# First expert layer of a two-layer gated attention and expert kernel: two of four W2 chunks as three split matmuls, down products three units behind

## The chip, the cores and the metric

The kernel runs on one core of one Trainium2 chip. The metric is the device time of one execution in microseconds (us). Engines: TensorE (PE in the profile, its weight loads PEld), VectorE (DVE), ScalarE (ACT), GpSimd (POOL) and the DMA queue SyncE (SP).

## The reference

Activations are 2 x 512 tokens of width 128. Two layers, each a gated cross attention and a gated expert feed-forward. The change is in the first expert layer:

```python
x = x + tanh(g_xattn[0]) * _L0_xattn_ref(_layernorm(x), ctx_1024, ...)
x = x + tanh(g_ffn[0]) * _L0_ffn_ref(_layernorm(x), W1, b1, W2, b2, Wr, br)
x = x + tanh(g_xattn[1]) * _L1_xattn_ref(_layernorm(x), ctx_1024, ...)
x = x + tanh(g_ffn[1]) * _L1_ffn_ref(_layernorm(x), ...)

# _L0_ffn_ref: 8 experts, inner width 512, top 2 of the router by weight
h = gelu(einsum('td,edh->eth', xf, W1) + b1, approximate=False)
expert_out = einsum('eth,ehd->etd', h, W2) + b2
out = einsum('etd,te->td', expert_out, weights)
```

## The kernel before

All experts are computed for all tokens. A unit u of the first expert layer is one 128-wide chunk of the inner width of one expert for one batch of 512 tokens: u = 32 b + 4 e + c, so 64 units for 2 batches, 8 experts and 4 chunks. j = u // 4 counts expert-batches, 0 to 15.

Each engine has its own program, and they meet at semaphores. For unit u:

- `up(u)` (TensorE): W1 chunk times the tokens, as three reduced-precision (F32R) matmuls (`mm3`, lines 392 to 394): high x high, high x low, low x high. Weights and tokens were split into a high and a low part beforehand. It writes bank u%2 and waits for gelu of unit u-2.
- gelu (ScalarE, line 853): bank to `hf[u % 4]`; it waits until the down product of unit u-4 has read that buffer.
- `down(u)` (TensorE, line 632): W2 chunk times `hf`, one full-precision product (two instructions), summed over the four chunks of an expert in bank 2 + j%2. It is issued one unit behind: in iteration u of the loop TensorE does steps, `up(u+2)`, more steps, `down(u-1)`.
- `spread(j)` (TensorE, line 622): broadcasts expert-batch j's router weights over partitions, into the same bank 2 + j%2, ahead of its down products. In iteration u with u%4 = 3 it is the first thing, for j = u//4 + 1. ScalarE (`spread_in`, line 845) copies it to `wb` right behind the gelu of that unit. For j of 2 and more, `spread(j)` waits until `weigh(j-2)` has read the bank (`mult_done`).
- `weigh(j)` (VectorE, line 1146): bank 2 + j%2 times `wb`, into `prod`. It stands at u%4 = 2, ahead of the steps, in iteration 4j+6. `accumulate(j)` (GpSimd, line 338) adds `prod` to `accT`.

`PACE` places the other work (attention and router of the other batch, then of the next layer) by unit: a step at 6.5 runs in iteration 6, between the up and the down product on TensorE, and at the same place of the other engines' loops. Steps that the prediction speaks of: q_exp 6 (ScalarE) and q_norm 6.5 (VectorE), resid 17 and norm_r 18.5 in the first pass; back and resid_b 3, norm_x 6.5, scores and sub (softmax maxima and differences) 10.5 to 13, exp 14, turn_o 22 and evac_o 22.5, resid 23, norm_r 26 in the second. Units 32 to 63 are the second pass, where step 6.5 is unit 38. The rstd of a layernorm (`power`, line 310) is made on GpSimd between two VectorE steps.

Weights come through a ring of three raw buffers (`a_in`, `b_in`). ScalarE makes the high part (`high0` for W1, `high1` for the second layer), GpSimd the low part (`rest0`, `split1`), and SP loads the next expert when `conv0` or `conv1` says that the buffer is free. W2 stays in full precision in eight buffers `w2f`, loaded by eight transfers. The second layer's down weights already are split in two parts, `wd`, and its inner activations in `hhi` and `hlo`.

Of the kernel before, what the change touches and what calls it, by code (L numbers as in the profile page):

```python
# [13 lines left out]
P = 128  # L14
# [29 lines left out]
U0 = NE * CH0  # L44
U1 = (NE + 1) * CH1
NHF = 4
NH = 4
NRAW = 3

# [75 lines left out]
def build(nc, const, x, ctx, attn_w, cols, rows, tail_row, router_w, b2_twice, w1, w2, gate_up_w, down_w, out):  # L125
    with ExitStack() as stack:
        def sb(name, shape, dt=F32):
            return stack.enter_context(nc.sbuf_tensor(name, shape, dt))
# [10 lines left out]
        def K(name, n):  # L139
# [69 lines left out]
        wd = [[sb(f"wd_{p}{i}", [P, CH1 * C], F32R) for p in ("hi", "lo")] for i in range(NE + 1)]  # L209
        w2f = [sb(f"w2f{i}", [P, CH0, C]) for i in range(NE)]  # L210
        xhi = sb("xhi", [P, B, T], F32R)
# [11 lines left out]

        names = """const_in const2_in const3_in x0_in x1_in ctx_in raw0_in raw1_in w2_in vec_in row_in tail_in bias_part bias_set small_in spread_set
            wt_ps wt_done cx_ps cx_done kv_ps kmax_done kexp_done ksm_done v_done kc_ps kvt_done m2_ps m2_done
            k1_ps k1_done kb_done vsel_ps vsel_read vb_done
            veps_done rstd_done xn_done xnT_ps xnT_done q_ps qsub_done qexp_done mchain qsm_done qT_ps qT_done y_ps x_done
            split_hi split_lo lg_ps rsub_done rexp_done wfirst w_done wT_ps wT_done b2_ps acc_init
            conv0_hi conv0 up_done gelu_done down_done wb_ps wb_done mult_done accum_done
            back_ps qt_ps qt_done sc_ps sub_done p_done pt_ps pt_done pv_ps o_done oT_ps oT_done chain   # L230
# [5 lines left out]
        def loaded(i):  # L236

            return sum(16 if n < NE else 32 for n in range(i % NRAW, i + 1, NRAW))

# [27 lines left out]
        def _(sp):  # L267
# [8 lines left out]
            for i in range(NE + NE + 1):  # L276
                if i == 1:
                    sp.dma_start(wr_sb[:, :, :], router_w.rearrange("p (l e) -> p l e", l=2)).then_inc(s["small_in"], 16)
                    sp.dma_start(b2x2[:, :], b2_twice).then_inc(s["small_in"], 16)
                    sp.dma_start(cst[:, EARLY:], const[:, EARLY:KEPT]).then_inc(s["const2_in"], 16)  # L280
                    sp.dma_start(spread_raw, const[0:2 * NE, KEPT:]).then_inc(s["const3_in"], 16)
                if i == NRAW:
                    for e in range(NE):
                        sp.dma_start(w2f[e][:, :, :], w2[e].rearrange("(k p) d -> p k d", p=P)).then_inc(s["w2_in"], 16)
                if i >= NRAW:
                    p = i - NRAW
                    sp.wait_ge(s["conv0"] if p < NE else s["conv1"], p + 1 if p < NE else p - NE + 1)
# [17 lines left out]
        def _(pool):  # L305
# [6 lines left out]
            def rest0(e):  # L312

                pool.wait_ge(s["conv0_hi"], e + 1)
                pool.tensor_tensor(wa[e][1][:, :], a_in[e % NRAW][:, :], wa[e][0][:, :].bitcast(F32), ALU.subtract)\  # L315
                    .then_inc(s["conv0"], 1)

# [67 lines left out]
        def _(pe):  # L385
# [239 lines left out]
            def down(u):  # L625
                j, c = u // CH0, u % CH0
                if c == 0:
                    pe.wait_ge(s["wb_done"], j + 1)
                    if u < U0:
                        pe.wait_ge(s["w2_in"], 16 * NE)  # L630
                pe.wait_ge(s["gelu_done"], u + 1)
                pe.matmul(bank[2 + j % 2][:, :], w2f[j % NE][:, c, :], hf[u % NHF][:, :], start=c == 0, stop=c == CH0 - 1,  # L632
                          skip_group_check=True).then_inc(s["down_done"], 1)

            up(0)
            up(1)
            for u in range(2 * U0):
# [11 lines left out]
                steps(u // U0 + 1, u % U0 + 0.5, own)  # L649
                if u >= 1:  # L650
                    down(u - 1)

# [53 lines left out]
            gate_up(0)  # L706
            down(2 * U0 - 1)
            gate_up(1)
# [19 lines left out]
        def _(act):  # L728
# [4 lines left out]
            def high0(e):  # L733

                act.wait_ge(w_in[e % NRAW], loaded(e))
                act.copy(wa[e][0][:, :], a_in[e % NRAW][:, :]).then_inc(s["conv0_hi"], 1)  # L736

# [109 lines left out]
            for u in range(2 * U0):  # L847
# [3 lines left out]
                if u >= NHF:  # L851
                    act.wait_ge(s["down_done"], u - NHF + 1)
                act.activation(hf[u % NHF][:, :], bank[u % 2][:, :], ACT.Gelu, bias=bias).then_inc(s["gelu_done"], 1)  # L853
# [60 lines left out]
        def _(dve):  # L914
# [326 lines left out]
```

## Time and profile before

| | |
|---|---|
| median of 3 runs | 299.21 us (298.17 to 302.65) |
| profiled execution | 296.17 us, span 294.4 us |
| TensorE busy | 270.2 us (92%) |
| VectorE busy | 152.5 us (52%) |
| ScalarE busy | 153.7 us (52%) |
| GpSimd busy | 108.3 us (37%) |
| chain that ended last | TensorE 75%, VectorE 12%, ScalarE 5%, GpSimd 3% |
| line 632 (down product) in that chain | 18% of the span |

The span runs from the first to the last instruction. Busy times are sums over an engine's instructions; a matmul's recorded time holds its wait in the pipeline, so the spacing of starts says more than its length. The idle time of an engine costs something only where another one waits for it.

### The profile page before, as it was taken

How to read it: one execution, taken by the hardware profiler on the slowest of the kernel's cores; microseconds unless marked ns; L12 is line 12 of the kernel's file. 1: busy time of each engine (PE TensorE's matmuls, PEld its weight loads, DVE VectorE, ACT ScalarE, POOL GpSimd, SP SyncE). 2: the span in 40 equal slices, each digit the busy share in tenths (PEclk: the TensorE clock that was granted, in tenths of full speed). 3: DMA queues.
4: the chain of work that ended last, by engine and by line, in shares of the span. 5: the costliest groups of instructions: out<-in, count | busy, mean ns of one | idle time of the engine just before them, and what ended most of it. 6: DMA issues, size and time to landing. Idle time of an engine off the chain costs nothing.

```text
span 294.4 us, 3406 instructions
## 1 busy us (share of the span) xinstructions
PE 270.2 (92%) x1081; PEld 180.8 (61%) x1081; DVE 152.5 (52%) x402; ACT 153.7 (52%) x264; POOL 108.3 (37%) x96
## 2 busy tenths in 40 slices
PE   2988799999999899999999999688899979999994
PEld 1767566555656455565766556446678756777782
DVE  3598681640362204456111884758444886465643
ACT  3226056854254765547645465365655545556552
POOL 0305250151231013841341645745134614546440
PEclk9999999999999999999999999999999999999999
DMA  7962030110000000140110010000000000010001
GB/s 229 304 181 77 33 89 0 53 55 2 0 0 0 0 2 0 55 107 2 53 56 0 2 53 0 0 0 1 2 0 2 1 0 0 2 37 0 0 2 36
DMA packets 11772, 10.59 MB, mean 36 GB/s; under 512 B 907, under 2 KB 9177, under 8 KB 11755
## 3 DMA queue, kind: packets, MB, share of 16 engines
q1 hardware_dynamic: 11586, 10.29, 12.1%
q8 instruction: 9, 0.15, 0.2%
q10 hardware_dynamic: 169, 0.09, 0.1%
q14 instruction: 8, 0.07, 0.1%
HBM read 9.85 MB, written 0.52 MB: 35 GB/s over the span
## 4 chain that ended last, share of the span: by engine, by line
PE 75%; DVE 12%; ACT 5%; POOL 3%; issue 3%; DMA 1%; SPq 0%; DVEq 0%; ACTq 0%; POOLq 0%
PE bank L632 18%; PE bank L392 13%; PE bank L394 11%; PE bank L393 11%; PE bank L388 6%; PE bank L531 3%; PE bank L622 2%; DVE xn L938 2%; PE bank L682 2%; PE bank L507 2%; POOL rstd L310 2%; DMA accT<-in_attn_w 1%; PE bank L508 1%; PE bank L473 1%; PE bank L455 1%
## 5 line engine op out<-in xcount | busy, mean ns | idle before, releaser
L632 PE MATMUL bank<-hf,w2f 128*128 128x512 f32 x128 | 65.2, 592 | 0.0
L853 ACT ACTIVATE hf<-bank,vcols 128x512 f32<-128x512 f32 x64 | 42.9, 689 | 19.1 <-PE bank L394 18.9
L392 PE MATMUL bank<-xhi,wa_hi 128*128 128x512 f32 x72 | 45.9, 638 | 0.4 <-ACT hf L853 0.3
L338 POOL TENSOR_TENSOR accT<-accT,prodbuf 128x512 f32<-128x512 f32 x16 | 20.9, 1305 | 57.4 <-DVE prodbuf L1146 57.2
L1166 DVE TENSOR_TENSOR hf<-bank,prodbuf 128x512 f32<-128x512 f32 x36 | 24.8, 689 | 29.1 <-ACT prodbuf L880 29.0
L372 POOL TENSOR_TENSOR hlo<-hf,hhi 128x512 fp32r<-128x512 f32 x17 | 21.9, 1291 | 44.3 <-ACT hhi L886 44.3
L393 PE MATMUL bank<-xlo,wa_hi 128*128 128x512 f32 x72 | 28.8, 401 | 0.0
L394 PE MATMUL bank<-xhi,wa_lo 128*128 128x512 f32 x72 | 28.8, 400 | 0.0
L1146 DVE TENSOR_TENSOR prodbuf<-bank,wb 128x512 f32<-128x512 f32 x16 | 11.0, 690 | 32.6 <-PE bank L632 32.6
L880 ACT ACTIVATE prodbuf<-bank 128x512 f32<-128x512 f32 x36 | 21.5, 597 | 12.3 <-PE bank L394 10.4
L392 PE MATMUL bank<-xwhi,wa_hi 128*128 128x512 f32 x64 | 27.2, 424 | 0.6 <-DVE hf L1166 0.4
L632 PEld LDWEIGHTS bank<-hf,w2f 128*128 128x128 f32 x128 | 23.6, 188 | 5.5 <-issue 0.5
L310 POOL TENSOR_TENSOR rstd<-veps,cst 128x8 f32<-128x8 f32 x8 | 13.1, 1643 | 33.4 <-DVE veps L931 33.4
L394 PE MATMUL bank<-xwhi,wa_lo 128*128 128x512 f32 x64 | 25.1, 392 | 0.0
L393 PE MATMUL bank<-xwlo,wa_hi 128*128 128x512 f32 x64 | 24.9, 390 | 0.0
L363 POOL TENSOR_TENSOR xwlo<-wb,xwhi 128x512 fp32r<-128x512 f32 x16 | 20.7, 1294 | 9.1 <-ACT xwhi L872 9.1
L845 ACT COPY wb<-bank 128x512 f32<-128x512 f32 x16 | 9.4, 586 | 27.4 <-PE bank L622 27.4
L392 PEld LDWEIGHTS bank<-xhi,wa_hi 128*128 128x128 f32 x72 | 13.9, 193 | 14.7 <-issue 11.2
L886 ACT CAST hhi<-hf 128x512 fp32r<-128x512 f32 x36 | 22.1, 613 | 1.4 <-DVE hf L1166 1.4
L315 POOL TENSOR_TENSOR wa_lo<-a_in,wa_hi 128x512 fp32r<-128x512 f32 x8 | 10.3, 1298 | 30.9 <-ACT wa_hi L736 30.9
L872 ACT CAST xwhi<-wb 128x512 fp32r<-128x512 f32 x16 | 10.0, 622 | 18.1 <-DVE wb L1159 18.1
L393 PEld LDWEIGHTS bank<-xlo,wa_hi 128*128 128x128 f32 x72 | 13.9, 194 | 8.5 <-issue 7.9
(171 smaller groups left out, 491.3 us busy)
## 6 DMA issues: line engine op xcount, KB each, us to landing
a_in<-in_gate_up_w SPq DMA_DIRECT2D x9, 256.0 KB, 2.7
a_in<-in_w SPq DMA_DIRECT2D x8, 256.0 KB, 3.8
w2f<-in_w SPq DMA_DIRECT2D x8, 256.0 KB, 5.6
b_in<-in_down_w SPq DMA_DIRECT2D x9, 128.0 KB, 2.7
cst<-in_const SPq DMA_DIRECT2D x1, 652.0 KB, 6.9
X<-in_x SPq DMA_DIRECT2D x2, 256.0 KB, 3.8
accT<-in_attn_w SPq DMA_DIRECT2D x2, 256.0 KB, 4.2
out<-X SPq DMA_DIRECT2D x4, 128.0 KB, 1.8
```

The costliest lines, as they stand in the source:

```text
L310: pool.tensor_tensor(flat(rstd[:, :, :]), flat(veps[:, :, :]), K("power", 2 * TB), ALU.pow).then_inc(s["rstd_done"], 1)
L338: pool.tensor_tensor(accT[:, b, :], accT[:, b, :], prod[j % 2][:, :], ALU.add).then_inc(s["accum_done"], 1)
L363: pool.tensor_tensor(xwlo[w % 2][:, :], xw[w % 2][:, :], xwhi[w % 2][:, :].bitcast(F32), ALU.subtract)\
L372: pool.tensor_tensor(hlo[v % NH][:, :], hf[v % NHF][:, :], hhi[v % NH][:, :].bitcast(F32), ALU.subtract)\
L392: pe.matmul(dst, w[0], x[0], start=start, stop=False, skip_group_check=True)
L393: pe.matmul(dst, w[0], x[1], start=False, stop=False, skip_group_check=True)
L394: return pe.matmul(dst, w[1], x[0], start=False, stop=stop, skip_group_check=True)
L632: pe.matmul(bank[2 + j % 2][:, :], w2f[j % NE][:, c, :], hf[u % NHF][:, :], start=c == 0, stop=c == CH0 - 1, skip_group_check=True).then_i ...
L853: act.activation(hf[u % NHF][:, :], bank[u % 2][:, :], ACT.Gelu, bias=bias).then_inc(s["gelu_done"], 1)
L880: act.activation(sg[v % 2][:, :], bank[v % 2 * 2][:, :], ACT.Silu).then_inc(s["silu_done"], 1)
L886: act.copy(hhi[v % NH][:, :], hf[v % NHF][:, :]).then_inc(s["hmhi_done"], 1)
L1166: dve.tensor_tensor(hf[v % NHF][:, :], bank[v % 2 * 2 + 1][:, :], sg[v % 2][:, :], ALU.mult).then_inc(s["hm_done"], 1)
```

## The change

Of each expert's four inner chunks, 1 and 3 get a W2 in two parts. Their down product is `mm3` of (`wd` high, low) and (`hhi`, `hlo`), which VectorE makes from `hf`: a copy to F32R and a subtraction. Chunks 0 and 2 stay as they are, with `w2f` half as wide. `high0` and `rest0` convert the W2 half as well, and SP issues three transfers per expert (W1, W2's odd chunks, W2's even chunks) in place of one, instead of eight for `w2f`.

The down product of unit u is issued in iteration u+3 and no longer u+1; `hf` has six buffers. `weigh` moves from u%4 = 2 to u%4 = 3 (iteration 4j+7), behind the new pair of VectorE operations of that unit; `high1` moves from u%4 = 2 to 3. The last three down products stand between `gate_up(0)` and `gate_up(1)`.

```diff
-NHF = 4
+NHF = 6
+LAG = 3
...
-                if i == NRAW:
-                    for e in range(NE):
-                        sp.dma_start(w2f[e][:, :, :], w2[e].rearrange("(k p) d -> p k d", p=P)).then_inc(s["w2_in"], 16)
...
                     sp.dma_start(a[:, :], w1[i]).then_inc(r, 16)
+                    rows = w2[i].rearrange("(k h p) d -> p h k d", p=P, h=2)
+                    sp.dma_start(d[:, :].rearrange("p (k d) -> p k d", k=HALF), rows[:, 1]).then_inc(r, 16)
+                    sp.dma_start(w2f[i][:, :, :], rows[:, 0]).then_inc(r, 16)
...
+                pool.tensor_tensor(wa[e][1][:, :], a[:, :], wa[e][0][:, :].bitcast(F32), ALU.subtract)
+                pool.tensor_tensor(wd[e][1][:, :], d[:, :], wd[e][0][:, :].bitcast(F32), ALU.subtract).then_inc(s["conv0"], 1)
...
+                if u % 2 == 0:
+                    pe.wait_ge(s["gelu_done"], u + 1)
+                    pe.matmul(bank[2 + j % 2][:, :], w2f[j % NE][:, c // 2, :], hf[u % NHF][:, :], start=c == 0, stop=False,
+                              skip_group_check=True).then_inc(s["down_done"], 1)
+                else:
+                    pe.wait_ge(s["lo_done"], k + 1)
+                    mm3(bank[2 + j % 2][:, :], [p[:, c // 2 * C:(c // 2 + 1) * C] for p in wd[j % NE]],
+                        (hhi[k % NH][:, :], hlo[k % NH][:, :]), False, c == CH0 - 1).then_inc(s["down_done"], 1)
...
-                if u >= 1:
-                    down(u - 1)
+                if u >= LAG:
+                    down(u - LAG)
...
-            down(2 * U0 - 1)
+            for u in range(2 * U0 - LAG, 2 * U0):
+                down(u)
...
+                act.copy(wa[e][0][:, :], a_in[e % NRAW][:, :])
+                act.copy(wd[e][0][:, :], b_in[e % NRAW][:, :]).then_inc(s["conv0_hi"], 1)
...
                 if u >= NHF:
-                    act.wait_ge(s["down_done"], u - NHF + 1)
+                    if u % 2 == 0:
+                        act.wait_ge(s["down_done"], u - NHF + 1)
+                    else:
+                        act.wait_ge(s["lo_done"], (u - NHF) // 2 + 1)
...
-                if u >= U0 and u % CH0 == 2:
+                if u >= U0 and u % CH0 == 3:
                     high1((u - U0) // CH0)
...
             for u in range(2 * U0):
-                if u % CH0 == 2 and u >= CH0:
+                if u % 2:
+                    k = u // 2
+                    dve.wait_ge(s["gelu_done"], u + 1)
+                    if k >= NH:
+                        dve.wait_ge(s["down_done"], 2 * (k - NH) + 2)
+                    dve.tensor_copy(hhi[k % NH][:, :], hf[u % NHF][:, :]).then_inc(s["hi_done"], 1)
+                    dve.wait_ge(s["hi_done"], k + 1)
+                    dve.tensor_tensor(hlo[k % NH][:, :], hf[u % NHF][:, :], hhi[k % NH][:, :].bitcast(F32), ALU.subtract)\
+                       .then_inc(s["lo_done"], 1)
+                if u % CH0 == 3 and u >= 2 * CH0 - 1:
                     weigh(u // CH0 - 1)
```

## Rows read from the trace of the kernel before

**Rows 1.** The page, busy time per engine: us, share of the span, instructions.
```profile
PE 270.2 (92%) x1081; PEld 180.8 (61%) x1081; DVE 152.5 (52%) x402; ACT 153.7 (52%) x264; POOL 108.3 (37%) x96
```
**Rows 2.** Stretches, the one of the layer: length, busy us (instructions), clock, DMA share.
```profile
46.70:175.40 128.70, 127.57 (x486) 77.59 (x484) 50.59 (x140) 72.77 (x118) 41.92 (x40) 1.00 0.09 25
```
**Rows 3.** Timeline of TensorE, one plain unit: start, us, engine, line, operation.
```profile
78.84 1.02 PE L632 MATMUL bank<-hf,w2f 128*128 128x512 f32 x2
...
79.93 0.40 PE L393 MATMUL bank<-xlo,wa_hi 128*128 128x512 f32 x1
80.17 0.40 PE L394 MATMUL bank<-xhi,wa_lo 128*128 128x512 f32 x1
80.40 1.02 PE L632 MATMUL bank<-hf,w2f 128*128 128x512 f32 x2
```
**Rows 4.** Timelines of VectorE and TensorE: weigh(13) and spread(15).
```profile
164.91 0.69 DVE L1146 TENSOR_TENSOR prodbuf<-bank,wb 128x512 f32<-128x512 f32 x1 [0.78 <-PE bank L632]
...
167.91 0.50 PE L622 MATMUL bank<-wT,spreadr 16*128 16x512 f32 x1
```
**Rows 5.** The waits: who for whom, us in total, times, the longest.
```profile
DVE prodbuf L1146 <- PE bank L632: 32.6, 10, 7.1
```
**Rows 6.** Timeline around q_norm of the second batch and spread(2).
```profile
55.95 0.69 DVE L973 TENSOR_TENSOR sd<-sd,kcum 128x512 f32<-128x512 f32 x1 [1.11 <-ACT sd L751]
...
57.23 0.69 ACT L853 ACTIVATE hf<-bank,vcols 128x512 f32<-128x512 f32 x1
...
57.97 0.50 PE L392 MATMUL bank<-xhi,wa_hi 128*128 128x512 f32 x1 [0.32 <-ACT hf L853]
...
59.59 1.81 DVE L980 TENSOR_TENSOR sd<-sd,qs 128x512 f32<-128x512 f32 x1
```
**Rows 7.** Timeline of VectorE, a cast and a subtraction like the new ones.
```profile
4.55 0.35 DVE L1069 CAST biasr<-sd 2x384 fp32r<-2x384 f32 x1 [4.55 <-DMA X<-in_x]
...
267.45 0.68 DVE L1170 TENSOR_TENSOR hlo<-hf,hhi 128x512 fp32r<-128x512 f32 x1
```
**Rows 8.** Timelines: resid of step 17, its power, and spread(5).
```profile
76.78 0.75 DVE L958 SCALAR_TENSOR_TENSOR X<-bank,tg,X 128x512 f32<-128x512 f32 x1 [7.00 <-PE bank L456]
...
79.21 1.65 POOL L310 TENSOR_TENSOR rstd<-veps,cst 128x8 f32<-128x8 f32 x1 [8.07 <-DVE veps L931]
...
81.35 0.50 PE L622 MATMUL bank<-wT,spreadr 16*128 16x512 f32 x1
```
**Rows 9.** Timelines of GpSimd and VectorE ahead of the layer.
```profile
38.37 2.50 POOL L315 TENSOR_TENSOR wa_lo<-a_in,wa_hi 128x512 fp32r<-128x512 f32 x2
...
40.18 0.73 DVE L999 TENSOR_TENSOR rt<-lg,top 128x32 f32<-128x32 f32 x1
```
**Rows 10.** Timelines: resid_b and norm_x of the second pass, and spread(10).
```profile
113.93 0.75 DVE L958 SCALAR_TENSOR_TENSOR X<-bank,tg,X 128x512 f32<-128x512 f32 x1 [3.44 <-PE bank L388]
...
118.04 2.56 DVE L938 TENSOR_SCALAR xn<-X,mv,rstd 128x128 f32<-128x128 f32 x4 [0.30 <-POOL rstd L310]
...
120.05 0.50 PE L622 MATMUL bank<-wT,spreadr 16*128 16x512 f32 x1
```
**Rows 11.** Timeline of VectorE, the maxima of sub_0; the differences take as long.
```profile
128.40 0.96 DVE L1041 TENSOR_REDUCE smax<-bank 128x4 f32<-128x308 f32 x4 [3.40 <-PE bank L508]
```
**Rows 12.** Timelines: spread(12) and the gelu of unit 47.
```profile
139.71 0.50 PE L622 MATMUL bank<-wT,spreadr 16*128 16x512 f32 x1
...
141.11 0.69 ACT L853 ACTIVATE hf<-bank,vcols 128x512 f32<-128x512 f32 x1
```
**Rows 13.** Timeline of VectorE, the rescaling of X in norm_r of the second pass.
```profile
170.09 2.57 DVE L950 TENSOR_SCALAR X<-X,rstd,gain 128x128 f32<-128x128 f32 x4
```
**Rows 14.** Timeline of TensorE, the first up products, and a pause in the second layer.
```profile
40.79 0.63 PE L392 MATMUL bank<-xhi,wa_hi 128*128 128x512 f32 x1
41.22 0.63 PE L393 MATMUL bank<-xlo,wa_hi 128*128 128x512 f32 x1
...
237.56 0.66 PE L388 MATMUL bank<-cst,xn 128*128 128x128 f32 x4 [2.19 <-DVE xn L938]
```

More of the change, by code:

```diff
@@ L45 @@
 U1 = (NE + 1) * CH1
-NHF = 4
+NHF = 6
+LAG = 3
 NH = 4
+HALF = CH0 // 2
 NRAW = 3
@@ L209, in build @@
         wd = [[sb(f"wd_{p}{i}", [P, CH1 * C], F32R) for p in ("hi", "lo")] for i in range(NE + 1)]
-        w2f = [sb(f"w2f{i}", [P, CH0, C]) for i in range(NE)]
+        w2f = [sb(f"w2f{i}", [P, HALF, C]) for i in range(NE)]
         xhi = sb("xhi", [P, B, T], F32R)
@@ L222, in build @@
         xwlo = [sb(f"xwlo{i}", [P, T], F32R) for i in range(2)]
-        names = """const_in const2_in const3_in x0_in x1_in ctx_in raw0_in raw1_in w2_in vec_in row_in tail_in bias_part bias_set small_in spread_set
+        names = """const_in const2_in const3_in x0_in x1_in ctx_in raw0_in raw1_in vec_in row_in tail_in bias_part bias_set small_in spread_set
             wt_ps wt_done cx_ps cx_done kv_ps kmax_done kexp_done ksm_done v_done kc_ps kvt_done m2_ps m2_done
@@ L228, in build @@
             split_hi split_lo lg_ps rsub_done rexp_done wfirst w_done wT_ps wT_done b2_ps acc_init
-            conv0_hi conv0 up_done gelu_done down_done wb_ps wb_done mult_done accum_done
+            conv0_hi conv0 up_done gelu_done hi_done lo_done down_done wb_ps wb_done mult_done accum_done
             back_ps qt_ps qt_done sc_ps sub_done p_done pt_ps pt_done pv_ps o_done oT_ps oT_done chain
@@ L236, in loaded @@
         def loaded(i):
-            return sum(16 if n < NE else 32 for n in range(i % NRAW, i + 1, NRAW))
+            return sum(48 if n < NE else 32 for n in range(i % NRAW, i + 1, NRAW))
         block = stack.enter_context(nc.Block())
@@ L314, in rest0 @@
                 pool.wait_ge(s["conv0_hi"], e + 1)
[L315 to L316 removed]
+                a, d = a_in[e % NRAW], b_in[e % NRAW]
+                pool.tensor_tensor(wa[e][1][:, :], a[:, :], wa[e][0][:, :].bitcast(F32), ALU.subtract)
+                pool.tensor_tensor(wd[e][1][:, :], d[:, :], wd[e][0][:, :].bitcast(F32), ALU.subtract).then_inc(s["conv0"], 1)
             def split1(n):
@@ L625, in down @@
             def down(u):
-                j, c = u // CH0, u % CH0
+                j, c, k = u // CH0, u % CH0, u // 2
                 if c == 0:
                     pe.wait_ge(s["wb_done"], j + 1)
[L629 to L633, printed above, removed]
+                if u % 2 == 0:
[6 more added lines that the diff above has]
+                        (hhi[k % NH][:, :], hlo[k % NH][:, :]), False, c == CH0 - 1).then_inc(s["down_done"], 1)
             up(0)
@@ L735, in high0 @@
                 act.wait_ge(w_in[e % NRAW], loaded(e))
-                act.copy(wa[e][0][:, :], a_in[e % NRAW][:, :]).then_inc(s["conv0_hi"], 1)
+                act.copy(wa[e][0][:, :], a_in[e % NRAW][:, :])
+                act.copy(wd[e][0][:, :], b_in[e % NRAW][:, :]).then_inc(s["conv0_hi"], 1)
             def high1(n):
```

## The prediction

> **What bounds the kernel now.** I read the page first: busy shares and the chain that ended last. TensorE is busy 92% of the span, and no other engine is above 52% [rows 1]. Then I read the stretch of the first expert layer: in the 128.7 us from its first down product to its last units TensorE is busy 127.57, VectorE 50.59, ScalarE 72.77, GpSimd 41.92 [rows 2]. So this stage is TensorE's; whatever is put between its matmuls costs time one for one, and whatever is taken from them is gained.
>
> Next the timeline of TensorE, for what a unit costs. From one down product to the next is 1.56 us. The three reduced-precision matmuls of an up product start 0.235 apart, so they take 0.70, and the full-precision down product (two instructions) takes the other 0.86. One such matmul is recorded as 0.40 long, 0.17 more than the spacing: that is when its result is out [rows 3].
>
> Then I looked for what TensorE waits for at spread(j), the matmul that broadcasts the next router weights into the bank that expert-batch j-2 has just left. It waits for mult_done j-1, that is for VectorE's weigh(j-2). Before, weigh(13) starts at 164.91 and spread(15) at 167.91: done 2.3 us early [rows 4]. Of the waits I then took VectorE's 32.6 us ahead of weigh [rows 5]: they are harmless for that reason, since VectorE waits for TensorE and not the other way round.
>
> **The products themselves.** Of 64 down products 32 (chunks 1 and 3) become three split matmuls: 0.70 instead of 0.86, the spacing of [rows 3]. 32 x 0.16 = 5.0 us gained. Both bounds are near: 4.5 to 5.5. The same number of products is still outstanding or done when the layer ends (down 61 to 63 now stand behind gate_up(0) instead of down 63 alone, with the same matmuls ahead of the last), so the tail costs nothing.
>
> **The order of weigh and spread.** This is the large term. Let m be the expert-batch that begins at unit 4m. Down 4m-1, the last of expert-batch m-1, was issued in iteration 4m; with LAG 3 it is the last thing in iteration 4m+2. The first thing of iteration 4m+3 is spread(m+1), which needs weigh(m-1), which needs that very down product. Nothing stands between them. TensorE waits 0.17 for the result, 0.03 to start VectorE, 0.69 for the multiply [rows 4], 0.05 to start again (the release from ScalarE: 57.92 to 57.97 [rows 6]): 0.94, with the 0.07 by which a spread could be issued ahead, 1.0 us. VectorE's new work does not lengthen it in a plain place: unit 4m+3's gelu ends 0.9 after its up product, high part 0.4, low part 0.68 give 2.1, while TensorE has down, up, down = 2.26 to do.
>
> The high part has no row of its own: a cast of 2 x 384 takes 0.35, a two-input operation of 128 x 512 0.68 [rows 7]. I take 0.4, bounds 0.35 and 0.7; even 0.7 leaves the plain place at 1.0. The Trainium skill (VectorE: DVE Perf Modes, § Mode 2×_2P) has a one-source copy within SBUF run two results a cycle; by that the high part would be an estimated 0.3, and the sum some 0.5 us less.
>
> There are 14 such places, j = 2 to 15. Six are plain (j = 3, 4, 6, 7, 8, 13): 6.0 us. At the others VectorE must also finish, ahead of weigh, what its order now puts there, because weigh moved from the start of u%4=2 to u%4=3, behind the steps in between and behind the high and low parts, here 1.1 together:
>
> - **j=2.** q_norm (6.5) runs ahead of weigh(0). It starts at 55.95 behind the exp, and without the GpSimd operation beside its last part (1.81 us instead of 0.69) it ends at 59.59 + 0.69 = 60.3. Parts 1.1, weigh 0.7: spread at 62.15, up(9) 0.4 later at 62.55, where it began at 57.97 [rows 6]. The chain hangs on gelu(6), which comes two down products earlier on both sides of that comparison. 4.6 us.
> - **j=5.** resid starts at 76.78, the rstd power at 79.21 to 80.86, then the normalising 1.1 (no GpSimd beside it now, as its accumulate follows weigh), parts 1.1, weigh 0.7: spread at 83.8 against 81.35 less the 0.3 that two cheaper products bring [rows 8]. 2.8 us.
> - **j=9.** 1.0, and then back, right behind it, waits for GpSimd's accumulate (1.25 to 1.28, as one of the pair of the same shape in [rows 9]) where only the spread of 0.43 stands: 1.0 more. 2.0 us.
> - **j=10.** resid_b at 113.93, normalising 118.04 to 120.60 (slow beside GpSimd's weight split), parts and weigh 1.85: 122.45, against TensorE's arrival at 120.05 less 0.3 [rows 10]. 2.7 us.
> - **j=11.** 1.0, and scores_2 waits for the first group's maxima and differences, 2 x 0.96 [rows 11], which now start behind weigh(9) and not right behind the scores; TensorE covers them with a spread and an up product, 1.15. 0.75 more, 1.75 us.
> - **j=12.** The low part of unit 47 waits for its gelu, which stands behind the exponentials and ends at 141.8; parts and weigh make 143.6, against 139.71 less 0.1 [rows 12]. 4.0 us.
> - **j=14.** gelu(55) stands behind the copy of turn_o's result: 0.85 more (an estimate: two ScalarE passes of up to 0.69 as in [rows 12] and the parts of 1.1, less the 1.4 of up and down that TensorE does meanwhile and the 0.2 of the plain wait's start). 1.85 us.
> - **j=15.** norm_r (26) normalises and then rescales X. The rescaling starts at 170.09 and ends at 172.66, slow beside GpSimd's accumulate and weight split; both now follow weigh(13), and without them these steps end at about 170.3 (1.1 for the last four in place of 2.57, and 1.2 off the wait ahead of them). Parts and weigh 1.85: 172.15 against 167.91 less 0.3 [rows 4, 13]. 4.6 us.
>
> Together 6.0 + 24.3 = 30.3 us.
>
> **The rest.** high1 (a ScalarE pass, under 0.69 by [rows 12]) moves behind spread_in, ahead of the next gelu, in seven expert-batches: 0.2 each is not covered, 1 us (0 to 3). Before the layer: GpSimd's 2.50 us pair of rest0 grows by 1.3, and VectorE's router operations already wait for it once (0.73 us for an operation on 32 columns) [rows 9]; they lead to the first gelu. 1 us (0 to 1.5). SP moves the same bytes: W1 of expert 3 no longer stands behind all of W2, and the W2 pieces of expert 0 now stand ahead of the late constants. The attention ahead of the layer covers that; if a piece came late, ScalarE's conversion of expert 0 would hold the exp behind it, which the 1.5 includes. I add nothing. The deeper gelu ring gains nothing: by then the buffers' readers are done anyway.
>
> Here what GpSimd does beside it is to be weighed. A VectorE operation of the low part's shape took 1.81 us with a GpSimd subtraction beside it [rows 6], against 0.68 alone [rows 7]. In plain places GpSimd's accumulate ends before the next high part can start, so I add nothing. The Trainium skill (SBUF — State Buffer, § Who interferes with whom) calls the shared pair an exclusive lock for whoever starts first, and counts copies as well; by that, high parts of the second batch would queue behind the weight splits, but they have over 3 us of slack there, and the sum stays as it is.
>
> **Sum.** -5.0 + 30.3 + 1 + 1 = +27.3 us. The profiled execution took 296.2 us (span 294.4), so 323.5; the median of the runs is 299.2, 3.0 higher. I put the forecast between, at 325 us.
>
> **Rivals.**
> *Only the plain wait.* If VectorE's side steps are done before TensorE gets to the eight special places, 14 x 1.0 - 5.0 + 1 = +10: 309. For it: VectorE is 39% busy. Against it: the order of its queue is fixed, and the chains above are waits, not load.
> *The clock falls.* At j = 2, 12 and 15 TensorE would stand still for over 4 us. Ahead of the layer, where its work is thin and scattered, its matmuls start 0.43 apart instead of 0.235, the spacing of 1.2 GHz rather than 2.4 [rows 14]. A dozen matmuls at 0.19 more, three times: +7, 332. Against it: a pause of 2.19 us later in the trace did no such thing, four transposes took 0.66 behind it [rows 14]. The Trainium skill (TensorE: Matmul & The Clock Gate, § HAM oscillation) expects it too: idle gaps bring the clock down.
> *Faster.* If spread found weigh done at every place, only the 5.0 us would remain: 291 by the profiled execution, 294 by the median. It turns on one thing: whether 0.94 us of other TensorE work lies between down 4m-1 and spread(m+1). In the order of the loop none does.
> *The products cost more.* Should a split down product take over 0.86 (it would need a spacing above 0.29), the gain turns into loss; it moves the sum by a few us only.
>
> **Numbers.** Forecast 0.66, plain wait only 0.15, clock 0.12, faster 0.04, and 0.03 for ends that cancel within 2% (about what a measurement of this kernel tells from no change). The range from 309 to 334 takes the rival at 309 and the clock; about 15 in 100 lie outside. Faster 0.04, same 0.03, slower 0.93.
>
> **What the new profile would show.** Right: TensorE idle ahead of the spread line, released by VectorE's prodbuf, 14 times, 1.0 us in plain places and 4 or more at j = 2, 12 and 15; VectorE's wait for the down product before weigh cut to almost nothing; the 32 full-precision down products 0.86, the split ones 0.70. Wrong: spread released early, so that no idle stands there; VectorE's high part far from 0.4 us; spacing of 0.43 after the long pauses (then the clock rival).

## The result, and the profile after

| | before | after |
|---|---|---|
| median | 298.69 us (297.97 to 302.65) | 335.19 us (334.2 to 338.39) |
| ratio, with interval | | 1.1249 [1.1193, 1.1305] |
| profiled execution | 296.17, span 294.4 | 334.95, span 333.0 |
| mean granted clock in it | 1.000 | 0.938 |

The change makes the kernel 12.5% slower. The forecast was 325 with a range to 334: the sign and most of the mechanism held, the size did not. In the profiled execution +38.8 us came where +27.3 were forecast. Ratios, here and below, compare executions within 1.5% of the fastest of their kernel, and none is given where only one came that near.

The page of the kernel after: busy times (against [rows 1]), the granted clock in 40 slices, the chain that ended last by engine, the groups of the new VectorE work and of the two kinds of down product, and that of `spread`. (32 of the 68 products in the row of L395 are of this layer, the rest of the second.)

```profile
PE 282.6 (85%) x1113; PEld 197.6 (59%) x1113; DVE 185.4 (56%) x466; ACT 156.7 (47%) x272; POOL 115.0 (35%) x104
...
PEclk9999976779999998897969977999999997999999
...
PE 64%; DVE 18%; issue 6%; POOL 5%; ACT 5%; DMA 1%; SPq 0%; DVEq 0%; ACTq 0%; POOLq 0%
...
L1166 DVE CAST hhi<-hf 128x512 fp32r<-128x512 f32 x32 | 14.2, 445 | 51.0 <-ACT hf L864 47.5
...
L634 PE MATMUL bank<-hf,w2f 128*128 128x512 f32 x64 | 38.2, 682 | 0.0
...
L395 PE MATMUL bank<-hhi,wd_hi 128*128 128x512 f32 x68 | 29.0, 426 | 0.7 <-DVE hlo L1190 0.7
...
L625 PE MATMUL bank<-wT,spreadr 16*128 16x512 f32 x16 | 8.8, 549 | 23.4 <-DVE prodbuf L1157 23.4
...
L1168 DVE TENSOR_TENSOR hlo<-hf,hhi 128x512 fp32r<-128x512 f32 x32 | 23.0, 718 | 1.1
```

VectorE's share of the ending chain went from 12% to 18%, and TensorE's from 75% to 64%. The last number in the row of L625 is new: TensorE stood idle for 23.4 us ahead of `spread`.

The stretch from the first `spread` to the start of `weigh(15)`, first of before, then of after (columns as in [rows 2]).

```profile
44.14:179.77 135.63, 134.50 (x511) 81.64 (x511) 52.39 (x145) 77.10 (x124) 44.12 (x42) 1.00 0.09 24
```
```profile
45.35:217.27 171.92, 146.26 (x542) 97.17 (x543) 82.34 (x208) 79.03 (x127) 46.78 (x44) 0.89 0.07 19
```

These two rows give the account. The stretch is 36.3 us longer. TensorE's idle time in it (length less busy) went from 1.1 to 25.7: +24.5. Its busy time went from 134.5 to 146.3: +11.8, although the new products are cheaper. Two experiments below ran the same products wholly at the full clock and had 130.7 busy. So the products brought -3.8, and 15.6 us of the busy time is put down to the clock, which fell from 1.00 to 0.89. (The waits of those two experiments differ from these, so both figures are estimates; another estimate below gives 17.1 for the clock.) Outside the stretch: +1.2 ahead of it, +1.1 behind it (with a clock of 0.98 there, against 1.00). Together 38.6, the difference of the spans.

The waits of the kernel after: who for whom, total, times, longest. The last row answers to [rows 5]: VectorE's wait ahead of `weigh` went from 32.6 to 7.2, not to almost nothing.

```profile
PE bank L625 <- DVE prodbuf L1157: 23.4, 14, 5.1
...
DVE prodbuf L1157 <- PE bank L397: 7.2, 8, 3.1
```

A plain place (j = 4) in the timeline of after:

```profile
82.38 0.39 PE L397 MATMUL bank<-hhi,wd_lo 128*128 128x512 f32 x1
82.80 0.69 DVE L1157 TENSOR_TENSOR prodbuf<-bank,wb 128x512 f32<-128x512 f32 x1 [0.20 <-PE bank L397]
83.55 0.18 PEld L625 LDWEIGHTS bank<-wT,spreadr 16*128 16x128 f32 x1 [1.21 <-DVE prodbuf L1157]
83.55 0.50 PE L625 MATMUL bank<-wT,spreadr 16*128 16x512 f32 x1 [0.79 <-DVE prodbuf L1157]
```

The last matmul of down 4m-1, VectorE's multiply 0.03 behind its end, and `spread` 0.06 behind the multiply, with nothing of TensorE between: the chain that was forecast. The place of j = 2, with VectorE first, and what TensorE does behind the pause:

```profile
63.77 0.68 DVE L991 TENSOR_TENSOR sd<-sd,qs 128x512 f32<-128x512 f32 x1
64.37 0.42 DVE L1166 CAST hhi<-hf 128x512 fp32r<-128x512 f32 x1
64.82 0.69 DVE L1168 TENSOR_TENSOR hlo<-hf,hhi 128x512 fp32r<-128x512 f32 x1
65.43 0.68 DVE L1157 TENSOR_TENSOR prodbuf<-bank,wb 128x512 f32<-128x512 f32 x1
...
66.17 0.79 PE L625 MATMUL bank<-wT,spreadr 16*128 16x512 f32 x1 [5.12 <-DVE prodbuf L1157]
...
67.48 0.63 PE L396 MATMUL bank<-xlo,wa_hi 128*128 128x512 f32 x1
67.91 0.63 PE L397 MATMUL bank<-xhi,wa_lo 128*128 128x512 f32 x1
68.34 1.87 PE L634 MATMUL bank<-hf,w2f 128*128 128x512 f32 x2
...
70.28 0.40 PE L396 MATMUL bank<-xlo,wa_hi 128*128 128x512 f32 x1
70.51 0.40 PE L397 MATMUL bank<-xhi,wa_lo 128*128 128x512 f32 x1
```

VectorE works without a gap from the last part of q_norm through the two new parts to `weigh(0)`. TensorE waits 5.12, and then its matmuls start 0.43 apart for almost 4 us and last 0.63 where they lasted 0.40. The windows of after, three stretches at a low granted clock and a long one without (length, busy us, clock, DMA share):

```profile
46.20:56.20 10.00, 10.00 (x28) 6.60 (x26) 3.59 (x7) 5.26 (x10) 1.97 (x2) 0.50 0.00 0
66.00:72.00 6.00, 5.83 (x15) 3.72 (x16) 2.22 (x3) 3.27 (x6) 2.94 (x3) 0.66 0.01 1
72.00:130.00 58.00, 49.05 (x194) 31.74 (x192) 24.98 (x62) 25.70 (x42) 11.72 (x9) 1.00 0.02 7
...
164.00:172.00 8.00, 6.25 (x21) 4.98 (x22) 2.24 (x6) 3.07 (x6) 3.56 (x4) 0.60 0.16 42
```

The second follows the wait of 5.12, the last one that of 4.11 at j = 12. The 58 us in between hold seven waits ahead of `spread`, six of 0.78 to 0.81 and one of 2.65, at 1.00.

### The profile page after: what moved, and what is told of

Same layout as the page of the kernel before. It is cut to its first block, busy times and chain, and to the rows that moved or that the text cites. A ratio compares the mean times of both kernels' runs of the same rounds, so it can differ in the third digit from the quotient of the medians.

```text
span 333.0 us, 3581 instructions
## 1 busy us (share of the span) xinstructions
PE 282.6 (85%) x1113; PEld 197.6 (59%) x1113; DVE 185.4 (56%) x466; ACT 156.7 (47%) x272; POOL 115.0 (35%) x104
## 4 chain that ended last, share of the span: by engine, by line
PE 64%; DVE 18%; issue 6%; POOL 5%; ACT 5%; DMA 1%; SPq 0%; DVEq 0%; ACTq 0%; POOLq 0%
PE bank L395 12%; PE bank L397 11%; PE bank L396 11%; PE bank L634 8%; PE bank L391 6%; DVE prodbuf L1157 3%; PE bank L534 3%; DVE xn L949 3%; POOL rstd L312 2%; PE bank L625 2%; PE bank L510 2%; PE bank L688 2%; POOL accT L341 2%; PE bank L476 1%; PE bank L511 1%
## 5 line engine op out<-in xcount | busy, mean ns | idle before, releaser
L341 POOL TENSOR_TENSOR accT<-accT,prodbuf 128x512 f32<-128x512 f32 x16 | 21.2, 1327 | 90.5 <-DVE prodbuf L1157 90.5
L395 PE MATMUL bank<-xhi,wa_hi 128*128 128x512 f32 x72 | 44.6, 620 | 0.1
L1166 DVE CAST hhi<-hf 128x512 fp32r<-128x512 f32 x32 | 14.2, 445 | 51.0 <-ACT hf L864 47.5
L634 PE MATMUL bank<-hf,w2f 128*128 128x512 f32 x64 | 38.2, 682 | 0.0
L397 PE MATMUL bank<-xhi,wa_lo 128*128 128x512 f32 x72 | 30.8, 428 | 0.0
L396 PE MATMUL bank<-xlo,wa_hi 128*128 128x512 f32 x72 | 30.8, 428 | 0.0
L395 PE MATMUL bank<-hhi,wd_hi 128*128 128x512 f32 x68 | 29.0, 426 | 0.7 <-DVE hlo L1190 0.7
L625 PE MATMUL bank<-wT,spreadr 16*128 16x512 f32 x16 | 8.8, 549 | 23.4 <-DVE prodbuf L1157 23.4
L395 PE MATMUL bank<-xwhi,wa_hi 128*128 128x512 f32 x64 | 27.6, 431 | 0.7 <-DVE hf L1186 0.4
L396 PE MATMUL bank<-hlo,wd_hi 128*128 128x512 f32 x68 | 26.7, 392 | 0.0
L397 PE MATMUL bank<-hhi,wd_lo 128*128 128x512 f32 x68 | 26.6, 392 | 0.0
L1168 DVE TENSOR_TENSOR hlo<-hf,hhi 128x512 fp32r<-128x512 f32 x32 | 23.0, 718 | 1.1
L395 PEld LDWEIGHTS bank<-xhi,wa_hi 128*128 128x128 f32 x72 | 15.3, 213 | 13.3 <-issue 11.0
```

Of the source, the lines that this page charges most:

```text
L341: pool.tensor_tensor(accT[:, b, :], accT[:, b, :], prod[j % 2][:, :], ALU.add).then_inc(s["accum_done"], 1)
L395: pe.matmul(dst, w[0], x[0], start=start, stop=False, skip_group_check=True)
L396: pe.matmul(dst, w[0], x[1], start=False, stop=False, skip_group_check=True)
L397: return pe.matmul(dst, w[1], x[0], start=False, stop=stop, skip_group_check=True)
L634: pe.matmul(bank[2 + j % 2][:, :], w2f[j % NE][:, c // 2, :], hf[u % NHF][:, :], start=c == 0, stop=False, skip_group_check=True).then_inc ...
L1168: dve.tensor_tensor(hlo[k % NH][:, :], hf[u % NHF][:, :], hhi[k % NH][:, :].bitcast(F32), ALU.subtract)\
```

## The experiments

The theory after the result: the loss is the order alone (`weigh` behind down products that are issued three units later), in two terms, waits ahead of `spread` and the lower clock behind them. Rivals: the new conversions and transfers, VectorE's new operations, or split products that cost more than full ones. In e7, e2 and e8 the odd chunks are multiplied by the W2 half of the even ones, so the odd half of W2 is left out of their results. In the table, the layer is the stretch from the first `spread` to `weigh(15)` in each profiled execution. "Clock" is the busy time above that at full clock: above 134.5 for full-precision products, above 130.7 for split ones.

| kernel | median, us | ratio to before | layer, us | idle | busy | clock |
|---|---|---|---|---|---|---|
| before | 298.69 | | 135.63 | 1.1 | 134.5 | 0 |
| after | 335.19 | 1.1249 | 171.92 | 25.7 | 146.3 | 15.6 |
| e7_loads_only | 303.46 | 1.0154 [1.0106, 1.0202] | 138.88 | 1.1 | 137.7 | 3.2 |
| e8_parts_unused | 307.60 | 1.0278 [1.0189, 1.0366] | 140.62 | 4.4 | 136.2 | 1.7 |
| e2_order_only | 324.63 | 1.0859 [1.0789, 1.0929] | 162.79 | 18.8 | 144.0 | 9.5 |
| e1_lag1 | 304.47 | 1.0199 [1.0124, 1.0273] | 141.61 | 6.9 | 134.7 | 4.0 |
| e3_spread_later | 316.79 | 1.0597 [1.0531, 1.0662] | 152.60 | 15.6 | 137.0 | 6.3 |
| e4_steps_behind | 335.31 | none | 170.59 | 23.8 | 146.8 | 16.1 |
| e5_lag3_no_wait | 319.45 | 1.0658 [1.0559, 1.0757] | 153.67 | 16.4 | 137.3 | 6.6 |
| e6_lag2 | 312.23 | 1.0423 [1.0313, 1.0533] | 145.54 | 9.3 | 136.2 | 5.5 |
| e9_lag2_hold | 308.06 | none | 140.54 | 9.8 | 130.8 | 0 |
| e10_parts_shared | 302.24 | 1.0141 [1.0091, 1.0192] | 139.38 | 8.8 | 130.6 | 0 |

### The order alone, the loads alone, VectorE's parts alone

**e7_loads_only.** From the kernel after, all down products in full precision, `LAG = 1`, `weigh` and `high1` back at u%4 = 2, VectorE's parts gone. The new transfers, the two-part conversion and six gelu buffers stay.

```diff
-LAG = 3
+LAG = 1
...
-                if u % CH0 == 3 and u >= 2 * CH0 - 1:
+                if u % CH0 == 2 and u >= CH0:
                     weigh(u // CH0 - 1)
```

> Order and lag of the kernel before (LAG 1, weigh at 2) and all down products in full precision, but with the changed loads and the conversions of half of W2 ahead of the layer (ScalarE 0.42 and GpSimd 0.73 us for each expert). The odd chunks use the W2 half loaded for the even ones, so that part of the product is left out of the result. This is the price of the conversions alone. The delay of the router's weights ahead of the layer is about 1.2 us, and where the clock falls there, 2 to 4 more: 299 to 303 us, ratio 1.00 to 1.015. If the rest of the loss of the LAG 2 version (312) sat here, it would be above 306.

303.46, and no idle beyond before's in the layer. The layer is 3.2 us longer than before, all of it clock (half from 46 to 53 us). TensorE's idle time ahead of the layer, released by the router's `wsplit`, is 1.20, as after (1.19).

**e2_order_only.** As e7, with `LAG = 3` and `weigh` and `high1` at u%4 = 3 kept. Full precision and no VectorE parts.

> The changed kernel with every down product in full precision again and without VectorE's high and low parts; order (LAG 3, weigh at 3), loads and conversions stay. The odd chunks are multiplied by the W2 half that is loaded for the even ones, so that part of the product is left out of the result. Theory A: the waits stay, 1.1 us shorter at the eight places where the parts stood ahead of weigh, and the products cost 5.0 us more: about 331 us (325 to 336). Rival B: 298 to 303 us.

324.63, just under the range that was expected: over e7 the order alone costs 21.2 us, with neither split products nor new VectorE work. The plain waits are the same 0.78. Those at j = 2, 5 and 15 are 3.71, 1.26 and 2.69 (after: 5.12, 2.65, 2.49), and at j = 12 it is a plain 0.78 instead of 4.11: that wait needs the low part held up by its gelu, as forecast. So loads and products are not the main cause. But the order alone is not the whole loss either: after is 10.6 us above e2. In the layer it has 6.9 us more of idle time and 6.1 more of clock, less the 3.8 of the products. That is what VectorE's parts add when they stand ahead of `weigh`.

**e8_parts_unused.** e7 with VectorE's 32 pairs put back, their results unused by the products.

> The same, and VectorE makes the high and low part of every odd unit, which no product reads (TensorE never waits for them). This is the price of VectorE's 64 operations, 37 us, alone. Theory D (they delay the attention and router steps behind them in VectorE's queue, for which TensorE and ScalarE wait): 3 to 6 us more than the version without them, 303 to 308 us, the waits at the exp of the second pass and at the router weights. Theory A alone (VectorE has room): within 1 us of it.

307.60, 4.1 over e7 by the medians; in the layer 3.3 us more of idle time, with 1.18 ahead of a `spread` and 2.14 ahead of the router's transposes. So VectorE's new work is not free, though the engine has idle time enough. It is also more than the 37 us that it takes in after (14.2 and 23.0 in the groups): 47.1 here. The row of its high parts:

```profile
L1160 DVE CAST hhi<-hf 128x512 fp32r<-128x512 f32 x32 | 21.2, 661 | 20.8 <-ACT hf L858 20.6
```

With `weigh` at u%4 = 2, GpSimd's accumulate runs beside the next unit's high part: the copy at 74.81 took 0.91, starting 0.66 into the accumulate of 1.28 at 74.15. In after no high part began beside an accumulate.

**e1_lag1.** Split products as after, but one unit behind, with `weigh` and `high1` where they were before.

```diff
-LAG = 3
+LAG = 1
```

> The changed kernel with its down products one unit behind again (LAG 1), weigh and high1 back at u%4 = 2; the split products, the six buffers, the loads and conversions stay. Theory A (the order makes the loss: spread waits for weigh, which waits for a down product just issued): all 14 waits go, the 5.0 us of cheaper products are left, less 1.2 us ahead of the layer: 295 us, ratio to before 0.985 to 0.99. Rival B (the split products, VectorE's 64 new operations or the new conversions make the loss): it stays above 310 us.

304.47, 30.7 under after: undoing the order removes nearly the whole loss. It is still 9 us over the 295 that was expected, and what stays hangs on another chain. Timeline of e1, VectorE and GpSimd, then TensorE, where q_norm ends:

```profile
62.10 1.52 POOL L318 TENSOR_TENSOR wa_lo<-a_in,wa_hi 128x512 fp32r<-128x512 f32 x1 [5.95 <-ACT wd_hi L744]
62.42 1.49 DVE L1166 CAST hhi<-hf 128x512 fp32r<-128x512 f32 x1
...
63.94 1.09 DVE L1168 TENSOR_TENSOR hlo<-hf,hhi 128x512 fp32r<-128x512 f32 x1
...
65.09 0.50 PE L395 MATMUL bank<-hhi,wd_hi 128*128 128x512 f32 x1 [2.37 <-DVE hlo L1168]
```

The down product, one unit behind, comes before its low part is there: 2.37 here, 2.89 at 176.86, where VectorE does the router. At both the clock then fell (0.57 from 66 to 70, 0.72 from 178 to 184). Here is what three units of distance would be for. And the high part took 1.49 beside a GpSimd subtraction, against 0.43 alone.

### What a pause costs in clock

Both kernels are the kernel before, with subtractions that VectorE makes ahead of unit 23's place and for which TensorE waits there, once: six of them in the short one (shown), ten in the long one.

```diff
+                if u == 23:
+                    pe.wait_ge(s["pause"], 1)
...
+                    for i in range(6):
+                        last = dve.tensor_tensor(spare[i][:, :], flat(w2f[6][:, :, :]), flat(w2f[7][:, :, :]), ALU.subtract)
```

> The kernel before with one pause added in its densest stretch: TensorE waits at the spread of unit 23 (recorded at 88.6 us) for six VectorE subtractions into spare buffers behind weigh(4). TensorE should stand still for about 2.8 us. If a pause costs only its length: +2.8 us and the spacing behind it stays 0.235. If the clock falls behind a pause of this size, as it did in the LAG 1 version after 2.4 and 2.9 us: spacing 0.43 for some 4 us after it and +4.5 to 5 us in all.

> The same with ten subtractions, a pause of about 5.2 us, the length of the wait that the changed kernel has at j = 2. If a pause costs only its length: +5.2 us. If the clock falls behind it: spacing 0.43 for 4 us or more, and +7 to 8.5 us in all.

Windows of the kernel with six subtractions, then of that with ten:

```profile
90.00:92.00 2.00, 0.46 (x2) 0.23 (x2) 2.00 (x4) 0.00 (x0) 0.00 (x0) 1.00 0.00 0
92.00:94.00 2.00, 2.00 (x6) 1.24 (x5) 0.08 (x1) 1.79 (x3) 0.00 (x0) 0.57 0.00 0
94.00:96.00 2.00, 2.00 (x8) 0.96 (x6) 0.00 (x0) 0.07 (x1) 0.00 (x0) 0.58 0.00 0
96.00:98.00 2.00, 2.00 (x12) 1.54 (x12) 0.00 (x0) 0.50 (x1) 0.00 (x0) 1.00 0.00 0
```
```profile
94.00:96.00 2.00, 0.00 (x0) 0.00 (x0) 2.00 (x4) 0.00 (x0) 0.00 (x0) 0.69 0.00 0
96.00:98.00 2.00, 1.09 (x2) 0.66 (x3) 1.46 (x3) 0.26 (x1) 0.00 (x0) 0.50 0.00 0
98.00:100.00 2.00, 2.00 (x5) 1.12 (x4) 0.00 (x0) 1.60 (x3) 0.00 (x0) 0.50 0.00 0
100.00:102.00 2.00, 2.00 (x9) 1.02 (x7) 0.00 (x0) 0.00 (x1) 0.00 (x0) 0.61 0.00 0
```

The short pause left TensorE idle for 2.38 us. From `spread(5)` to `spread(6)` took 9.71 against 7.26 before (+2.45, the pause), and the next four units 9.82 against 8.27: +1.55, with the clock at half behind the pause. The long one: idle 4.79, +4.85 in its own interval and +2.08 in the next, and the clock was down before the pause ended. By medians 301.82, ratio 1.0087 [1.004, 1.0133], and 307.37, ratio 1.0244 [1.0182, 1.0306], beside 300.23 of before. That is 7.1 us for the long pause, near the trace's 6.9, but only 1.6 for the short one, where the trace has 4.0. The medians mix executions with different falls of the clock elsewhere: before ranges from 295.98 (mean clock 1.000) to 303.23 (0.960), and the two shortest of the short pause, 299.65 and 299.81 at 0.994, are 3.7 and 3.8 above the former. In these traces each pause cost its length and then 1.55 and 2.08 us of clock.

### Moving the wait

**e3_spread_later.** `spread` and `spread_in` one unit later, so that an up and a down product stand between `weigh`'s input and `spread`.

```diff
-                if u % CH0 == 3 and u // CH0 + 1 < 2 * NE:
-                    spread(u // CH0 + 1)
+                if u % CH0 == 0 and u > 0:
+                    spread(u // CH0)
```

> The changed kernel with spread and ScalarE's copy of it one unit later (u%4 = 0 in place of 3), all else as changed. Theory A: an up, a down product and what else the unit has (1.5 us) now lie between the down product and the spread, so the plain waits of 0.8 to 1.0 us go and the long ones shrink by about 1.5 us each: 14 x 0.85 + 6 x 0.7 = 16 us less, and the pauses get shorter, so the clock falls less: 312 to 320 us. Rival B: no more than 3 us less than the changed kernel, 332 us or above.

316.79: 18.4 under after. Every plain wait is gone, and what stays at `spread` is what VectorE's steps make late: 2.21 at j = 2, 1.17 at j = 5, 2.14 at j = 15. The other 10 of its 15.6 us of idle time stand elsewhere, at the router's transposes, the accumulate and the softmax differences.

**e4_steps_behind.** VectorE's steps of units with u%4 = 2 moved behind the next unit's `weigh`.

```diff
+                if u % CH0 == 2:
+                    continue
+                if u % CH0 == 3:
+                    steps((u - 1) // U0 + 1, (u - 1) % U0, own)
+                    steps((u - 1) // U0 + 1, (u - 1) % U0 + 0.5, own)
```

> The changed kernel with VectorE's steps of units u%4 = 2 (q_norm 6.5, norm_r 18.5, route 26, norm_x 6.5, norm_r 26) moved behind the parts and weigh of unit u+1; all else as changed. Theory A as predicted: the plain waits stay, those of j = 2, 5, 10, 15 fall from 4.6, 2.8, 2.7, 4.6 to about 1: 10.7 us less by the waits alone, 324 us. Theory C (long pauses bring the clock down, and that makes the 11 us that the forecast missed): the granted clock's mean rises from 0.938 towards 0.97 and the time falls by about 5 us more, to 319. If the clock has nothing to do with the pauses it stays at 0.94 and the time at 324.

335.31 (329.49 to 336.61), where 319 to 324 was expected. In the layer 1.3 us is gained. The waits at j = 2, 5, 10 and 15 fell to 2.88, 0.78, 0.84 and 0.82, but the one at j = 3 rose to 2.88, and other steps now came late: idle 23.8 against 25.7. The 10.7 us less that were expected did not come. Its fastest execution is 5.7 under the median of after and the profiled one is not, so the times do not tell whether there is a small gain.

**e5_lag3_no_wait.** e3, with `weigh` back at u%4 = 2.

> The changed kernel, LAG 3 kept, with weigh back at u%4 = 2 (ahead of that unit's steps and of the parts of the next) and spread one unit later (u%4 = 0). Theory A: between the down product and the spread that depends on it lies a whole unit, and nothing else stands ahead of weigh, so none of the 14 waits is left but the one of back on the accumulate (j = 9, about 1 to 2 us). The split products give 5.0 us, the part ahead of the layer takes 1.2 and more if the clock falls there: 296 to 303 us, against 316.8 of the version with spread alone moved. If the distance of three units itself costs time, it stays above 310.

319.45, a clear miss: no wait is left at `spread`, and yet the idle time is 16.4, no less than in e3 (15.6). It moved to the readers of VectorE's and GpSimd's steps. Two rows of its TensorE timeline:

```profile
120.08 0.84 PE L391 MATMUL bank<-cst,accT 128*128 128x128 f32 x4 [2.23 <-POOL accT L341]
...
144.24 1.29 PE L510 MATMUL bank<-Kb,q2T 128*128 128x308 f32 x2 [4.04 <-DVE sd L1057]
```

`weigh` first in VectorE's iteration now waits for a down product that is issued late (31.3 us in all, against 7.2 in after), and the softmax steps queue behind it; GpSimd's accumulate, and with it the last transposes, come late in turn.

**e6_lag2.** Two units behind, `weigh` and `high1` at u%4 = 2.

> The changed kernel with LAG 2, weigh and high1 at u%4 = 2, spread where it was (u%4 = 3). With LAG 1 TensorE stood still twice for the low part (2.37 us behind q_norm, 2.89 behind norm_r) and the clock halved for about 4 us behind each. Two units are enough for both low parts, and weigh has one unit before the spread that waits for it: neither kind of wait, no fall of the clock inside the layer, 293 to 299 us (ratio 0.985 to 1.00). Rival: the split products themselves, with TensorE denser, bring the clock down; then it falls at places without a pause and the time stays at 303 or more.

312.23 (309.21 to 315.49), also a miss: 293 to 299 was expected. Waits of 1.18 for a low part, 2.58 for the exponentials and 1.92 for the router's weights.

**e9_lag2_hold.** e6, and GpSimd makes the low weight parts of the later experts only once the router is through (one `wait_ge` on `w_done`).

> The LAG 2 version with GpSimd's low parts of experts 4 and up held until the router weights of the first batch are done, so that they don't block VectorE's two-input operations there. The 1.2 us of idle TensorE ahead of the layer should go back to about 0.4: 0.8 to 1.2 us less than the LAG 2 version, 309 to 311 us; if the clock's fall between 34 and 52 us comes from that idle time, 2 to 4 us more than that.

Its profiled execution took 301.09, and the median was 308.06. The other three took 306.60 to 310.44 at a mean clock of 0.956 to 0.967, against its 0.971, and no trace shows where they lost it; so its time is no measure of the hold. In that profile the idle 1.2 ahead of the layer is gone, `spread(0)` stands at 43.81 (before 44.14, after 45.35), and the clock is 1.00 throughout the layer.

**e10_parts_shared.** e9, with the high part on ScalarE behind the next gelu, and VectorE's low part behind the steps of its unit.

```diff
+                if u % 2 == 0 and u > 0:
+                    hi_part(u - 1)
```

> The LAG 2 version with GpSimd held ahead of the layer, and the parts taken off the front of VectorE's queue: ScalarE makes the high part of unit u behind the gelu of u+1, VectorE only the low part, behind that unit's steps. Theory D (VectorE's new work delays the steps that TensorE waits for, 2.57 us at the exponentials and 1.93 at the router weights in the LAG 2 version): both waits fall by 1 us or more, and with the 5.0 us of cheaper products the time comes to that of the kernel before, 294 to 301 us. Rival (the waits come from weigh's place or from ScalarE): within 1 us of the LAG 2 version with the hold, 305 us or more.

302.24, just outside the expected 294 to 301. The router's wait fell from 1.93 to 0.81; that for the exponentials stayed at 2.57. It has the lowest median of the versions that use the split products, and is still 1.4% above before: 8.8 us idle against 3.8 gained.

## Why the prediction was right and wrong

**TensorE bounds the layer: held.** Whatever was put between its matmuls showed in the time.

**The products, -5.0: held, a bit high.** The split product starts its matmuls 0.23 apart (e1 and the plain unit of after), so 0.70 for 0.86; in the busy time of the whole layer it is 3.8. The high part, taken at 0.4, took 0.42 alone and 0.445 on average. A split product in after, and the start of the up product behind it:

```profile
78.97 0.40 PE L395 MATMUL bank<-hhi,wd_hi 128*128 128x512 f32 x1
79.21 0.39 PE L396 MATMUL bank<-hlo,wd_hi 128*128 128x512 f32 x1
79.43 0.39 PE L397 MATMUL bank<-hhi,wd_lo 128*128 128x512 f32 x1
79.66 0.40 PE L395 MATMUL bank<-xhi,wa_hi 128*128 128x512 f32 x1
```

**The plain wait: the chain was exact, its charge too high.** `spread` starts 1.17 behind the last matmul, 0.94 later than the spacing would let it, as worked out. But before, it did not start at the spacing either: the two instructions of the full product at 71.14 are followed by `spread` at 72.09, 0.09 beyond 0.86. And the 0.07 added for issue is not there. To a plain place (j = 4, 6, 7, 9) from the one ahead of it the distance to before grows by 0.51 to 0.53, which with the 0.32 of two cheaper products is 0.83, not 1.0. The two rows of before:

```profile
71.14 1.02 PE L632 MATMUL bank<-hf,w2f 128*128 128x512 f32 x2
72.09 0.50 PE L622 MATMUL bank<-wT,spreadr 16*128 16x512 f32 x1
```

**The special places.** Idle ahead of `spread`, forecast and measured:

| j | 2 | 5 | 9 | 10 | 11 | 12 | 14 | 15 | six plain | sum |
|---|---|---|---|---|---|---|---|---|---|---|
| forecast | 4.6 | 2.8 | 2.0 | 2.7 | 1.75 | 4.0 | 1.85 | 4.6 | 6.0 | 30.3 |
| measured | 5.12 | 2.65 | 0.78 | 1.05 | 0.78 | 4.11 | 1.66 | 2.49 | 4.73 | 23.4 |

The forecasts at 9 and 11 hold a second wait each (`back` 0.84, the scores 0.57 in the trace), so 1.6 and 1.35. At 15 VectorE was where the working put it: 1.11 for the rescaling, then parts and multiply from 200.96 to 202.76. TensorE was late, because it ran at the lower clock just before; the distance to before grew by 3.84 from j = 14 to 15, where 4.6 less 0.3 was forecast (its own terms give 4.5, not 4.6). Likewise at 10, behind a stretch at 0.72 from 130 to 136: a wait of 1.05 for 2.7, but the distance grew by 3.3. So part of what the waits fell short by was lost to the clock instead. This is an inference from times, not separated by a run.

**Conversions ahead of the layer, +1: held** (+1.2). VectorE's operation on 32 columns took 1.31 beside GpSimd's 1.28 us subtraction.

**High1, +1: not seen.** TensorE has no wait over 0.25 us in the layer that a gelu ended.

**The sum of waits and products: 5.4 too high.** 24.5 more idle, -3.8, +1.2: 21.9, where 27.3 was forecast. The number is 11.5 us off and not 16.9 because this surplus covered a part of what the clock took, which is luck.

**The step that failed: the clock.** The prediction gave it 0.12 as a rival and +7, three falls of 12 matmuls, on the strength of [rows 14]: a pause of 2.19 us had not brought it down. The profile shows 15.6 us of it in the layer. The clock was at half in seven stretches of it (length, busy us, clock, DMA share):

```profile
46.20:56.40 10.20, 10.20 (x28) 6.60 (x26) 3.79 (x7) 5.26 (x10) 1.97 (x2) 0.50 0.00 0
63.20:70.00 6.80, 3.83 (x7) 2.11 (x7) 3.27 (x6) 2.58 (x5) 0.94 (x1) 0.50 0.01 1
131.50:134.90 3.40, 3.40 (x8) 2.00 (x7) 2.62 (x13) 1.14 (x2) 1.62 (x1) 0.50 0.00 0
152.00:155.40 3.40, 3.40 (x7) 2.05 (x7) 2.75 (x13) 0.78 (x2) 1.72 (x2) 0.50 0.19 48
165.60:172.40 6.80, 6.65 (x21) 5.17 (x22) 1.07 (x4) 3.07 (x6) 3.56 (x4) 0.50 0.23 61
192.90:196.30 3.40, 3.40 (x8) 1.99 (x7) 3.07 (x13) 0.95 (x2) 1.08 (x1) 0.50 0.01 2
203.20:206.60 3.40, 3.40 (x8) 1.98 (x8) 0.97 (x2) 2.27 (x4) 3.25 (x4) 0.50 0.00 0
```

Matmuls start 0.43 apart there in place of 0.235, so about half of TensorE's busy time is extra, an estimate of 17.1 us in all, beside the 15.6 from the account. Three things were wrong. It was taken to be an either/or, though the long waits were already in the forecast. Only j = 2, 12 and 15 were counted, but the clock is also low from 46 to 56, behind pairs of short waits (from 131, behind 0.78 and 0.84; from 152, behind 0.78 and 0.57) and from 193, behind 1.66. The same two pairs brought no fall in e2. And one pause of 2.19 us was taken to tell what a pause does: within the dense layer, pauses of 2.37 and 2.38 us did bring the clock down (e1, six subtractions). The Trainium skill (TensorE: Matmul & The Clock Gate, § HAM oscillation) describes a loop of waits and bursts that starts every burst cold; by that rule the trace agrees, with 0.66 in the window behind the wait of 5.12, though not at j = 5, where 2.65 brought no fall. In size the rival was right for what it named: by the same estimate 1.9 at j = 2, 3.3 at j = 12 and 1.7 at j = 15, 6.9 for its 7. The other 10 are the falls that it did not name: 5.1 from 46 to 56, and 1.7 in each of three.

How much of the fall from 46 to 56 belongs to the idle 1.2 us ahead of it stays open. e2, with 1.19 there as well, had it too (46 to 58), and e3 and e6 were at half until 52; e9 and e10, without that idle time, were at full clock from 44 on. That speaks for a tie, but no run changed it alone. The kernel of the long pause, which up to there is the kernel before, had 0.82 of idle time and was at half until 50 as well, and executions of before range from 296.0 us at a mean clock of 1.00 to 303.2 at 0.960.

## What to carry to other kernels

When a consumer is moved later on an in-order engine, look at the shortest chain between two engines that the move leaves without cover, and count it once per repetition: 0.83 us, 14 times, was not visible in any busy share. Price long waits with what the clock does behind them, and treat the fall as part of the same case, not as a rival to it. Moving a wait off the instruction that shows it may only hand it to the next reader (e5: none left at `spread`, the same idle time), so compare idle sums over the stage.

## What the runs showed of the hardware that was not expected

- The length of a pause alone does not tell what the clock does. Pauses of 2.37, 2.38, 4.79 and 2.49 us (after, j = 15) brought it down; those of 2.65 (after, j = 5), 2.69 (e2, j = 15) and 2.58 (e6) did not. Pairs of waits under 0.9 did in after, and the same pairs did not in e2. Where it fell behind one of the isolated pauses, it cost 1.55 and 2.08 us.
- The high part, a copy of 128 x 512 to F32R in SBUF, takes 0.42 to 0.43 us on VectorE, and 1.49 beside a GpSimd subtraction; a 0.19 us operation took 1.31. The Trainium skill (SBUF — State Buffer, § Who interferes with whom) has the shared port pair as an exclusive lock; the trace agrees, since both lasted until GpSimd's operation had ended (GpSimd 62.10 + 1.52 = 63.62, VectorE 62.42 + 1.49 = 63.91; GpSimd 40.81 + 1.28 = 42.09, VectorE 40.83 + 1.31 = 42.14). It does not agree for GpSimd's operation on 128 x 8 (1.65 us from 195.22 in after): the copy that began at 195.33 took 0.43.
- Of an operation and its release little is lost: 0.03 us from the end of a matmul's record to VectorE's start, 0.06 from VectorE's end to TensorE's start.
